# Attention and feed-forward: a third head's mask on GpSimd, the context scaled earlier on VectorE, and the third W1 quarter loaded after bias tile 13

## What was changed

Three edits. From step 6 on GpSimd adds the mask to heads 0, 1 and 2 instead of 0 and 1; TensorE's mask product remains for head 3. Since VectorE may read the scores of the GpSimd heads once all their products are done, its wait count for the first heads is one higher there. VectorE scales the context of step s - 2 after the bias work of head 3 and ahead of what else it does there, instead of behind it. And the load of the third W1 quarter stands in the queue behind bias tile 13 instead of behind bias tile 15; the fourth stays behind tile 15.

```diff
--- before.py
+++ after.py
@@ -114,7 +114,7 @@
 
 W1_SPLIT_AT = {0: (9, 10), 1: ((9, 1), (10, -1), (10, 1), (11, -1)), 2: ((12, -1), (12, 1), (12, 2), (13, -1))}
 
-MASKS_FROM, POOL_HEADS = 2, (0, 1)
+MASKS_FROM, MASKS_MORE_FROM = 2, 6
 BO_AT = 2
 
 
@@ -309,11 +309,14 @@
             return ops.tensor_tensor(wv[1][:, half], raw_v[:, half], wv[0][:, half].bitcast(F32), ALU.subtract)
 
         def on_pool(s, head):
-            return s >= MASKS_FROM and head in POOL_HEADS
+            return head < pool_heads(s)
+
+        def pool_heads(s):
+            return 0 if s < MASKS_FROM else 2 if s < MASKS_MORE_FROM else 3
 
         def pool_units(s, head):
 
-            return len(POOL_HEADS) * (s - MASKS_FROM) + POOL_HEADS.index(head) + 1
+            return sum(pool_heads(k) for k in range(s)) + head + 1
 
         def raw_weights_split(engine, s):
 
@@ -363,12 +366,11 @@
                         load_w1(0)
                     if s == 6:
                         sp.dma_start(wo[:, :, :], a["L1_cond_Wo"].rearrange("(t p) n -> p t n", p=P)).then_inc(wo_in, 16)
-                    if s == 8:
-                        load_w1(1)
+                    if s in (8, 13):
+                        load_w1(1 if s == 8 else 2)
                     if s == 10:
                         sp.dma_start(shared.ids[:, :], a["expert_ids"].partition_broadcast(P)).then_inc(shared.expert_in, 16)
                         sp.dma_start(shared.experts[:, :, :], a["experts_t"]).then_inc(shared.expert_in, 16)
-                load_w1(2)
                 load_w1(3)
                 sp.wait_ge(shared.w1_split[2], DT)
                 sp.dma_start(shared.raw[:, :, :], a["L1_cond_W2"][0:D].rearrange("(t p) n -> p t n", p=P)).then_inc(shared.w2_in[0], 16)
@@ -428,7 +430,7 @@
                 g_.tensor_tensor(wk[1][:, 1:, :], raw_k[:, 1:, :], wk[0][:, 1:, :].bitcast(F32), ALU.subtract).then_inc(rest_split_k, 1)
                 pool.wait_ge(mask_made, T)
                 for s in range(MASKS_FROM, STEPS):
-                    for head in POOL_HEADS:
+                    for head in range(pool_heads(s)):
                         masked(s, head)
                     if s == BO_AT:
                         add_bo()
@@ -553,7 +555,7 @@
                                            ALU.mult, ALU.subtract).then_inc(rest_split_q, 1)
 
                 def bias_and_max(s, head):
-                    dve.wait_ge(scores_ready, GH * s + max(head, 1) + 1)
+                    dve.wait_ge(scores_ready, GH * s + max(head, pool_heads(s) - 1, 1) + 1)
                     if on_pool(s, head):
                         dve.wait_ge(bias_masked, pool_units(s, head))
                     else:
@@ -663,9 +665,9 @@
                             spoil(s)
                             if s:
                                 take_turned(s - 1, 1)
+                            if s >= 2:
+                                take_ctx(s - 2)
                         others(s, i)
-                    if s >= 2:
-                        take_ctx(s - 2)
                 invert(STEPS - 1)
                 take_turned(STEPS - 1, 1)
                 take_ctx(STEPS - 2)
```

## What the kernel has to compute

```python
def _L1_cond_ref(src, src_mask, timestep, attention_bias, ...):
    emb = silu(_sin_emb(timestep)) @ W_ada + b_ada
    scale, shift = jnp.split(emb[:, None, :], 2, axis=-1)
    x = _ln(src) * (1.0 + scale) + shift
    q, k, v = (x @ Wq + bq), (x @ Wk + bk), (x @ Wv + bv)      # split into 16 heads
    scores = einsum('bhqd,bhkd->bhqk', q / sqrt(HEAD_DIM), k)
    scores = scores + attention_bias                            # 8 x 16 x 512 x 512
    scores = where(src_mask, -inf, scores)
    ctx = einsum('bhqk,bhkd->bhqd', softmax(scores), v)
    x = x + (ctx @ Wo + bo)
    h = _ln(x) * g2 + beta2
    ff = _gelu2(h @ W1 + b1) @ W2 + b2
    return x + ff
```

## Baseline

| what | value |
|---|---|
| time, median of 3 runs | 307.33 us (305.74 to 308.04) |
| the profiled execution | 305.36 us, span of its slowest core (core 2) 303.6 us |
| spans of cores 0 to 7 | 299.7, 303.0, 303.6, 299.7, 302.3, 297.5, 301.3, 301.5 us |
| VectorE's wait for the third W1 quarter, cores 0 to 7 | 5.6, 9.1, 9.9, 6.4, 6.9, 6.6, 7.9, 8.0 us |
| busy on core 2: TensorE, VectorE, ScalarE, GpSimd | 90%, 67%, 51%, 33% |
| one GpSimd mask addition, 128x512 | 1.16 us median, 28 of them |
| GpSimd's last part of the first W1 quarter | ends at 96.1 us |
| first score products of steps 8 to 15 | 98.3, 105.7, 113.1, 120.2, 136.5, 146.1, 152.6, 160.1 us |
| attention stage, from the first scores to the last context | about 36 to 173 us |

### One profiled run, no edit

The page is one execution under the profiler, slowest core; times in us unless marked ns, Lnnn a source line. Parts: engine busy times, 40 slices in busy tenths (PEclk is TensorE's granted clock), DMA queues, the critical chain, the costliest instruction groups (busy, mean ns, idle before and its releaser), DMA issues. The chain is left out here.

```text
span 303.6 us, 5511 instructions; the slowest of 8 cores (297.5 to 303.6 us)
## 1 busy us (share of the span) xinstructions
PE 272.2 (90%) x2063; PEld 209.9 (69%) x2078; DVE 204.3 (67%) x463; ACT 154.5 (51%) x306; POOL 99.2 (33%) x109
## 2 busy tenths in 40 slices
PE   7888999896999998619888899999999998999893
PEld 7886778674776775316555599888888876787531
DVE  4937457467587579157886790769886399475794
ACT  3646479576577676225666252576475031323313
POOL 1531302999956533210330130000000006472860
PEclk9996899999799999966999999999999999999998
DMA  6999998848547333850400001995235200100103
GB/s 136 341 334 271 294 342 261 269 151 266 152 138 279 141 139 140 228 190 0 140 0 2 2 0 26 207 315 163 71 126 208 105 0 0 38 18 19 36 2 138
DMA packets 14186, 43.18 MB, mean 142 GB/s; under 512 B 1336, under 2 KB 1860, under 8 KB 11856
## 3 DMA queue, kind: packets, MB, share of 16 engines
q1 hardware_dynamic: 14160, 42.83, 44.8%
HBM read 41.75 MB, written 1.05 MB: 141 GB/s over the span
## 5 line engine op out<-in xcount | busy, mean ns | idle before, releaser
L706 ACT ACTIVATE at_probs<-at_probs,at_neg_max 128x512 f32<-128x512 f32 x64 | 46.0, 720 | 36.5 <-DVE at_neg_max L561 36.1
L894 PE MATMUL at_ps_p<-padded,at_probs 128*128 128x128 f32 x256 | 36.8, 284 | 14.1 <-DVE at_probs_t L571 13.3
L894 PEld LDWEIGHTS at_ps_p<-padded,at_probs 128*128 128x128 f32 x256 | 31.7, 147 | 24.5 <-ACT at_probs L706 16.0
L1047 PE MATMUL shared<-h_hi,weights 128*128 128x512 f32 (+1 forms) x152 | 42.0, 361 | 0.3 <-PEq L327 0.3
L1546 PE MATMUL ff_acc<-weights,ff_act_hi 128*128 128x512 f32 x128 | 42.0, 409 | 0.0
L401 POOL TENSOR_TENSOR at_probs<-at_probs,at_masked_add 128x512 f32<-128x512 f32 x28 | 32.5, 1186 | 25.5 <-DMA at_probs<-in_fside_Bx16xSxS 25.5
L561 DVE CUSTOM_DVE_ANT_0 at_probs<-shared,at_probs 128x512 f32<-128x512 f32 x48 | 31.5, 686 | 13.3 <-PE shared L877 6.7
L839 PE MATMUL at_ps_m<-weights 128*128 128x512 f32 x108 | 29.9, 419 | 1.4 <-ACT weights L763 1.4
L1047 PEld LDWEIGHTS shared<-h_hi,weights 128*128 128x128 f32 x152 | 27.1, 189 | 5.0 <-issue 0.5
L716 ACT COPY at_probs_t<-at_ps_p 128x512 f32<-128x512 f32 x47 | 26.2, 579 | 7.2 <-PE at_ps_p L894 7.2
L1546 PEld LDWEIGHTS ff_acc<-weights,ff_act_hi 128*128 128x128 f32 x128 | 23.4, 189 | 6.1 <-issue 1.4
(11 more groups left out here) (255 smaller groups left out, 552.6 us busy)
## 6 DMA issues: line engine op xcount, KB each, us to landing
at_probs<-in_fside_Bx16xSxS SPq DMA_DIRECT2D x16, 1024.0 KB, 7.0
raw<-in_L_cond_W SPq DMA_DIRECT2D x4, 1024.0 KB, 8.5
at_w_ada<-in_L_cond_W_ada SPq DMA_DIRECT2D x4, 512.0 KB, 9.9
at_raw_b<-in_L_cond_W SPq DMA_DIRECT2D x2, 1024.0 KB, 11.0
ff_raw<-in_L_cond_W SPq DMA_DIRECT2D x2, 1024.0 KB, 6.1
at_probs<-in_x SPq DMA_DIRECT2D x2, 512.0 KB, 6.0
at_probs_t<-in_L_cond_Wv SPq DMA_DIRECT2D x1, 1024.0 KB, 16.3
at_rows<-in_attention_rows SPq DMA_DIRECT2D x1, 1024.0 KB, 18.2
```

What stands on the lines that cost most here:

```text
L706: nc.scalar.activation(tile_of(s, head), tile_of(s, head), ACT.Exp, scale=-1.0, bias=neg_max[s % 2][:, head:head + 1], accum_out=sums[s % ...
L894: last = nc.tensor.transpose(ps_p[u % 2][:, t * P:(t + 1) * P], tile_of(s, head)[:, t * P:(t + 1) * P], ident[:, :])
L1047: last = nc.tensor.matmul(shared.banks[i % SCORE_BANKS][:, tokens], lhs, rhs, start=(k == 0 and tokens.start == 0), stop=(k == len(pairs) ...
```

## Timing with the edit

Run time went down by 2.8%.

The changed kernel takes 299.05 us (median of four executions; one of them, 318.04 us, ran with one die at a lower clock and is left out of the ratio) against 306.86 us for the kernel before on the same chip: ratio 0.9722, 95% interval 0.9649 to 0.9795, some 8.5 us less. The forecast was 296.1 us in a range of 292.5 to 300.5.

What follows compares the result with a forecast made beforehand. TensorE was taken as close to full in steps 8 to 10, with step 11 held by the wait for the third W1 quarter. 307.3 - 8.2 (wait) - 2 (clock) - 1 (third head) = 296.1 us, range 292.5 to 300.5.

Steps and rivals of the forecast that it cites:

- Issue time and readiness: Third W1 quarter's load, behind bias tile 13: leaves at roughly 106 us, is there at 118 us, and the wait goes.
- 8.2 us from the wait: Step 11: the wait for the third W1 quarter goes; longest core span less its own wait 295.4 against 303.6 us.
- 2 us from the clock: From 120.2 us on, step 12 included: clock lost to the standstill (0.83 and 0.76 granted) returns, 2 us back.
- 1 us gained from the third head on GpSimd: Attention steps: ten mask products leave TensorE, each holding up work by 0.21 us; VectorE nearly as busy, so 1 us.
- Nothing for the earlier scaling of the context: VectorE's context scaling, placed earlier in the step: counted as no gain.
- The way in which it could have ended slower: GpSimd's ten further additions fall behind VectorE, bias tiles 14 and 15 arrive late: 311 us; slower by over 1%: 0.02.

## Looking back

### Why the prediction was right, and where a term missed

**The main cause.** The gain is the moved load. A step is one of the 16 steps of attention. Before, VectorE stood for 5.6 to 9.9 us in step 11 on the eight cores, because the third W1 quarter was issued only after the last bias tile, 2 us before its first use, and the other engines stood behind it. Moved behind bias tile 13 it leaves at 106 us and is there in time: step 11 falls from 14.0 to 6.4 us in the median. With this move alone the kernel takes 296.6 us against 306.5 (ratio 0.968, 0.962 to 0.974); with everything but this move it takes 307.3 us (ratio 1.002, 0.998 to 1.005).

**Issue time and readiness: right.** The forecast had the load leave at about 106 us and be there at 118 us. It left at 106.2 us on core 4, landed at 114.8 us, earlier than forecast, and no core waits for it any more. Bias tiles 14 and 15, now behind it, were late for nobody on VectorE: from step 6 on it never stood for more than 0.15 us for a mask addition in the profiled execution.

**8.2 us from the wait plus 2 us from the clock: near as a sum, partly by luck.** The forecast for the two was 10.2 us, and the kernel with only the load moved was 9.9 us faster. But its steps account for less: step 11 became 7.7 us shorter in the median and step 12 1.0 us, steps 6 to 14 together 8.6 us. The rest of the 9.9 us was not located; the time is that of the slowest of eight cores. The clock's term was sized too high: step 12, slowed to 9.6 us at a granted clock of 0.75 to 0.85, came to 8.6 us at full clock, 1 us and not 2. It had been measured against its neighbours of 6.5 to 7.5 us, and not against its own work on VectorE, which is busy there for 8.3 of 8.7 us (core 4, only the load moved). In the changed kernel, leaving out most of one subtraction per tile took step 12 from 9.3 down to 7.6 us; the clock was only the limit that happened to be on top. With GpSimd's additions beside it gone the step was 8.4 us, VectorE busy for 7.3 of it.

**1 us gained from the third head on GpSimd: the step that failed, with the wrong sign.** The forecast took this gain because ten mask products leave TensorE. TensorE's steps 8 and 9 did become shorter, by 0.2 us each, just the 0.21 us that one such product holds up. But the additions that GpSimd took over hold up VectorE's instructions that read two operands from SBUF or copy within it: a W1 subtraction takes 1.32 us instead of 0.68, a rounding 0.77 instead of 0.41, a 4-column addition 1.10 instead of 0.16. I had counted whether GpSimd is in time, and not what its work does to VectorE. Three places show it. Step 7 takes 6.9 us with three heads and 6.3 with two. In step 10 the additions for bias tiles 13 and 14 meet VectorE, and each row of them is one addition longer: 7.6 us, and 7.5 us also with the load put back, against 6.7 to 7.1 us with two heads or with the additions ended at step 12. And the additions for the last tile ran, before, while VectorE stood still for the load, and cost nothing; the shorter step 11 put them into step 12, which at full clock is 9.3 us with three heads and 8.6 or 8.7 with two. The changed kernel spends 67.0 us in steps 6 to 14 and the one with only the load moved 65.6, although it also has the earlier context scaling; in a direct comparison on one chip three heads took 300.7 us and two heads 298.9. With GpSimd's additions for steps 13 to 15 given back to TensorE, step 12 was 8.4 us on all cores instead of 9.3. In the changed kernel's profiled execution six of eight cores moreover had a low clock in step 13 (0.77 to 0.85) and up to 7.2 us there instead of 6.5; with only the load moved none had. What brought the low clock about was not tested, and in a profile of the same kernel on another chip only two of eight cores had one below 0.9 there. The whole-kernel times of two and three heads overlap, so the size of this loss, 1 to 2 us, rests on the step lengths and medians. Against the forecast gain of 1 us that is a miss of 2 to 3 us; with the clock's 1 us it covers the 3 us by which the measured 299.05 us lie above the forecast of 296.1.

**Nothing for the earlier scaling of the context: a small miss.** Step 6 fell from 8.6 to 7.5 us with it, since the W1 rounding that follows then starts at another point of GpSimd's additions and isn't held up (0.42 instead of 1.36 us on one core, two heads on GpSimd in both kernels). It gives back 0.2 us in step 14. That it shortens the step is measured; that it would do so in another place of the kernel isn't.

**The way in which it could have ended slower** (GpSimd behind, bias tiles 14 and 15 late, 311 us) did not come. What came instead is a rarer thing of the same origin: on six of the 40 cores seen in the five profiles of kernels with a third head, an addition of four columns took 5.3 us and step 8 about 3.5 us more. It helps to explain why these kernels' times scatter (299.7 and 300.5 us beside 296.4 us in one case); for executions without a profile that is an inference.

### What to carry to other kernels

In a queue in which every load waits for something, a load inherits the wait of the one ahead of it. Compare each load's issue with its first use, and move it forward to just behind the last entry that it needs; here that was one line and 3%. When a standstill is removed, look for what ran hidden in it, and for the second limit of the steps that follow it. And count work given to GpSimd twice, once as its own time and once as the time by which it lengthens VectorE's SBUF-to-SBUF instructions; rows of GpSimd work without gaps are the worst form of it.

### What the runs showed of the hardware

A VectorE addition of 4 columns with both operands in SBUF, 0.16 us alone, took 5.28 or 5.29 us on six cores, each time within an unbroken row of six 1.13 us additions on GpSimd and ending with that row. So it waited for several GpSimd instructions, not for one. The Trainium skill, "SBUF — State Buffer", section "Who interferes with whom", says that the one that comes second blocks until the first has finished; here the measurement goes further, the wait spanned more than four of them. On 22 of the 40 cores with a third head on GpSimd the same addition in the same step was let in when the GpSimd addition then running had ended (about 0.8 us), and on three cores one addition later (1.95 us). What decides between these was not found: on one core with 5.29 us the addition came 1.49 us after the row of six began, and on core 4 of the changed kernel 1.52 us after a row began, where it took 0.82 us.
